# One-hot matmuls for the token list, layer 1's weight transposes moved behind the experts, no clears on Pool

### What is the reference?

```python
x = layernorm(x + L0_attn(x, q_kernel, k_kernel, v_kernel, out_kernel))
x = layernorm(x + L0_ffn(x, ...))     # shared expert + routed expert
x = layernorm(x + L1_attn(x, W_qkv, b_qkv, W_out, b_out))
x = layernorm(x + L1_ffn(x, ...))

def L0_ffn(x):                        # x: 2048 tokens x 256, 8 experts, 512 wide
    logits = x @ router_w.T
    top_vals, top_idx = top_k(logits, 1)
    scores = sigmoid(top_vals at top_idx, -inf elsewhere)
    xr = x[None] * scores.T[:, :, None]
    gate, up = split(einsum('eth,ehf->etf', xr, gate_up_proj))
    routed = einsum('etf,efh->eth', up * silu(gate), down_proj)
    shared = silu(x @ shared_gate_w) * (x @ shared_up_w) @ shared_down_w
    return shared + routed.sum(axis=0)
```

### What was edited?

The list of tokens by slot no longer goes through DRAM. VectorE splits each slot into a tile number (slot / 128) and a position in the tile, and builds two one-hot arrays in bfloat16: `pos_hot` (128 positions for each of 16 token columns) and `pick` (24 tiles for each column, once times the column number and once times the token's number in the column). Sixteen accumulated matmuls of `pos_hot` by `pick` give both parts of the token number, and VectorE joins them. This step ID now stands between Su1 and Su2 of the last group. The steps Wq0 to Wq2 and Wo0 stand after cL0 of layer 1, evicted by ScalarE instead of VectorE. The ones of `cv_aug` are written by ScalarE at the place of cL0, and only in the half that is read as ones; the rows of ones in `ck_stack` are loaded by a DMA. Pool has neither the scatter nor the two memsets.

```diff
--- before.py
+++ after.py
@@ -78,8 +78,8 @@
 -Sg1 -R0 -Sg2 -Sg3 | -Su0 | +T0 | +T1 +T2 -Su1 | -Su2 | -Su3 | -D0 | -D1 |"""
 A_LAST = """.V0 -F0 -F1 | -G0 -F2 | | -F3 | -G1 -P0 -P1 | | -N0 | -N1 | -R0 | | | | | | | |"""
 A_END = """-F0 -F1 =Sg0 -G0 -F2 -F3 =Sg1 -G1 -P0 =Sg2 =Sg3 =Su0 -P1 =Su1 =Su2 -N0 =Su3 =D0 -N1 -R0 =D1 RK0 -Sg0 -Sg1
--Sg2 -Sg3 -Su0 -Su1 -Su2 -Su3 -D0 -D1 ID0 Wq0 Wq1 Wq2 Wo0"""
-C_START = """Wb0 Wat0 Wat1 Wat2 Wu0 Wul0 Wu1 Wul1 Wu2 Wul2 Wu3 Wul3 cL0 Wd0 Wd1 cX0 cL1 Wd2 Wd3 cX1 cQ0 cQ1 cK0 cQ2
+-Sg2 -Sg3 -Su0 -Su1 ID0 -Su2 -Su3 -D0 -D1"""
+C_START = """Wb0 Wat0 Wat1 Wat2 Wu0 Wul0 Wu1 Wul1 Wu2 Wul2 Wu3 Wul3 cL0 Wq0 Wq1 Wq2 Wo0 Wd0 Wd1 cX0 cL1 Wd2 Wd3 cX1 cQ0 cQ1 cK0 cQ2
 cK1 cQ3 cK2 cV0 cK3 cV1 Wdl0 Wdl1 +cL0 Wdl2 +cX0 +cL1 Wdl3 +cX1 m +cQ0 m +cK0 m m +cQ1 m m m m +cK1 m m
 +cQ2 m m m +cK2 m m +cQ3 m m m m +cK3 m m m m m m m m m m m m m m m m m m m m +cV0 m m m m m cM0 +cV1"""
 C_FIRST = """+m | | +m +m | +m | +m +m | +m +m +m +m | +m +m +m | +m +m +m +m +m | +m +m +m +m | +m +m +m | +m +m | +m
@@ -233,7 +233,7 @@
         idxf = place([NT, 1])
         score = place([NT])
         score_e = place([NT])
-        id_row = place([P])
+        iotap = place([P])
         small_at = top[0]
         rs = place([8])
         rs_q = place([8])
@@ -266,6 +266,13 @@
         hh_t = place([2, NF, P])
         yg = place([2, C])
         x1_last = place([NC_, S])
+        pos_hot = hh.rearrange("p h n -> p (h n)").bitcast(BF16).rearrange("p (t n) -> p t n", t=TT)
+        pick = sg[:, 0, 0:TT * 24].bitcast(BF16).rearrange("p (t n) -> p t n", t=TT)
+        tile_hot = sg[:, 1, 0:TT * 12].bitcast(BF16).rearrange("p (t n) -> p t n", t=TT)
+        tile_i = xg[:, 0, 0:TT].bitcast(I32)
+        tile_f = xg[:, 0, 32:32 + TT]
+        pos_f = xg[:, 0, 64:64 + TT]
+        id_hi = xg[:, 0, 96:96 + MT]
         assert top[0] <= zone_end, (top[0], zone_end)
 
         x1_of = [x1_t] * (B - 1) + [x1_last]
@@ -296,7 +303,9 @@
 
         top[0] = gu_at
         cq_stack = place([2, NH, S], BF16)
+        k_one_at = top[0]
         ck_stack = place([2, NH, S], BF16)
+        k_one_rows = arena[STACK:STACK + 2, k_one_at:top[0]]
         assert top[0] <= dn_at
         top[0] = dn_at
         cv_aug = place([2, NT, NH, 2 * HD])
...
@@ -456,7 +462,8 @@
             for dst, name in ((cosb, "cos"), (sinb, "sin"), (upper, "upper")):
                 sp.dma_start(dst, ins[name]).then_inc(s_const, 16)
             for dst, src in ((w_o, ins["out_kernel"].rearrange("(c p) n -> p c n", p=P)), (tok_id, ins["tok_id"]),
-                             (n_rw[0:E], ins["router_w"]), (iotae, ins["iotae"]), (iotaj, ins["iotaj"])):
+                             (n_rw[0:E], ins["router_w"]), (iotae, ins["iotae"]), (iotaj, ins["iotaj"]),
+                             (iotap, ins["iotap"])):
                 sp.dma_start(dst, src).then_inc(s_small, 16)
             for b in range(1, B):
                 sp.dma_start(x_sb[:, NT * b:NT * b + NT, :], x_rows[b]).then_inc(s_x[b], 16)
@@ -499,8 +506,6 @@
                 sp.wait_ge(xs_ready, b + 1)
                 sp.dma_start(xs_dram[S * b:S * (b + 1), :].rearrange("(t p) c -> p t c", p=P), xs).then_inc(s_xs, 16)
 
-            sp.wait_ge(s_zrow, 1)
-            sp.dma_start(id_dram.rearrange("(j p) a -> j (p a)", p=P), id_row[0:MT, :]).then_inc(s_zero, 16)
             layer0_stacks(0)
             gate_up_load((0, 1, 2))
             layer0_stacks(1)
@@ -517,9 +522,6 @@
             for e in range(E):
                 sp.dma_start(dn[:, e, :, :], ins["down_proj"][e].rearrange("(f p) n -> p f n", p=P)).then_inc(s_dn, 16)
             xs_store(3)
-
-            sp.wait_ge(s_scat, 16 * TT)
-            sp.dma_start(id_row[0:MT, :], id_dram.rearrange("(j p) a -> j (p a)", p=P)).then_inc(s_idr, 16)
 
 
             consumed(sp, ("D", B - 1, 0))
@@ -553,6 +555,7 @@
             sp.wait_ge(y_full, MT)
             for dst, src in ((bv_b, ins["b_qkv"][2 * C:3 * C]), (bo_b, ins["b_out"]), (bd_b, ins["b_down"])):
                 sp.dma_start(dst, src.rearrange("(a n) -> a n", a=1).to_broadcast([P, C])).then_inc(s_bias, 16)
+            sp.dma_start(k_one_rows, ins["bf16_ones"]).then_inc(kones, 16)
 
             for step in c_steps:
                 n, b, i = step
...
@@ -694,15 +697,13 @@
                     flat = onehot.rearrange("p t e -> p (t e)")
                     products(step, [((P, 0, P), [(upper, flat)]), ((P, P, 2 * P), [(ones, flat)])])
                 elif n == "ID":
-                    pe.wait_ge(s_idr, 16)
-                    transposes(step, [(0, id_row[0:MT, :], ident[0:MT, 0:MT], P)])
-                elif n == "Wq":
-                    pe.wait_ge(s_proj, 32)
-                    transposes(step, [(P * (2 * r + c), n_qkv[:, 2 * i + r, cols(c)], ident, P)
-                                for r in range(2) for c in range(2)])
-                elif n == "Wo":
-                    transposes(step, [(P * (2 * r + c), n_o[:, r, cols(c)], ident, P)
-                                for r in range(2) for c in range(2)])
+                    dst = take(pe, step)
+                    for t in range(TT):
+                        if t % (TT // 2) == 0:
+                            pe.wait_ge(hot_ready, t // (TT // 2) + 1)
+                        last = nc.tensor.matmul(dst[:, 0:48], pos_hot[:, t, :], pick[:, t, :], start=(t == 0),
+                                                stop=(t == TT - 1))
+                    last.then_inc(full_of(step), 1)
 
 
             def xg_turn(j, half, n, i):
@@ -746,7 +747,7 @@
             pe.wait_ge(experts_ready, 1)
             pe.wait_ge(s_gu, 16 * E)
             pe.wait_ge(s_dn, 16 * E)
-            for last in (("Wq", 0, 1), ("Wq", 0, 2), ("Wo", 0, 0)):
+            for last in (("Su", B - 1, NF - 1), ("D", B - 1, 0), ("D", B - 1, 1)):
                 consumed(pe, last)
             e0 = expert(0)
             xg_turn(0, 0, 0, 0)
@@ -778,7 +779,14 @@
             pe.wait_ge(s_nat, 16 * 10)
             for step in c_steps:
                 n, b, i = step
-                if n == "Wat":
+                if n == "Wq":
+                    pe.wait_ge(s_proj, 32)
+                    transposes(step, [(P * (2 * r + c), n_qkv[:, 2 * i + r, cols(c)], ident, P)
+                                for r in range(2) for c in range(2)])
+                elif n == "Wo":
+                    transposes(step, [(P * (2 * r + c), n_o[:, r, cols(c)], ident, P)
+                                for r in range(2) for c in range(2)])
+                elif n == "Wat":
                     pieces = ([(P * c, n_ua[:, c, :], ident, RANK) for c in range(2)] if i == 0 else
                               [(P * r, n_da[:, 4 * (i - 1) + r, :], ident, RANK) for r in range(4)])
                     transposes(step, pieces)
@@ -838,7 +846,8 @@
                     k = head0 * B + headc * b + i
                     if i == 0:
                         pe.wait_ge(s_m, 32 * (b + 1))
-                        pe.wait_ge(kones, 1)
+                        pe.wait_ge(kones, 16)
+                        pe.wait_ge(v_ones, 1)
                     for g in range(4):
                         h = 4 * hg + g
                         if g % 2 == 0:
@@ -967,13 +976,24 @@
 
             for step in c_steps:
                 n, b, i = step
-                if n == "Wu":
+                if n in ("Wq", "Wo"):
+                    dst = w1_qkv[:, :, 2 * P * i:2 * P * (i + 1)] if n == "Wq" else w1_o
+                    src = filled(act, step).rearrange("p (r c n) -> p r c n", r=2, c=2)
+                    nc.scalar.activation(dst.rearrange("p c (r n) -> p r c n", r=2), src, copy).then_inc(free_of(step), 1)
+                elif n == "Wu":
                     c, half = i // 2, i % 2
                     nc.scalar.activation(w_up[:, c, 512 * half:512 * half + 512], filled(act, step), copy)\
                       .then_inc(free_of(step), 1)
                 elif n == "Wd":
                     nc.scalar.activation(w_dn[:, 2 * i:2 * i + 2, :].rearrange("p r n -> p (r n)"), filled(act, step), copy)\
                       .then_inc(free_of(step), 1)
+                elif n == "cL" and b == 0 and i == 0:
+
+                    act.wait_ge(y_full, MT)
+                    for r in range(2):
+                        last = nc.scalar.activation(cv_aug[:, r, :, :, HD:2 * HD].rearrange("p t h d -> p (t h) d"),
+                                                    ones[:, 0:NT * NH].unsqueeze(2).to_broadcast([P, NT * NH, HD]), copy)
+                    last.then_inc(v_ones, 1)
                 elif n in ("cX", "cG", "cN"):
                     dst = {"cX": c_x_t, "cG": c_a_t, "cN": c_x3_t}[n]
                     src = filled(act, step).rearrange("p (t c n) -> p t c n", t=2, c=2)
...
@@ -1219,6 +1238,24 @@
                     link(nc.vector.tensor_tensor(rank, rank, onehot, ALU.mult))
                     link(nc.vector.tensor_reduce(slotf, rank, AX.X, ALU.add))
```

(52 more changed lines are left out.)

### Where does the old version spend its time?

The page is one execution under the profiler, slowest core; times in us unless marked ns, Lnnn a source line. Parts: engine busy times, 40 slices in busy tenths (PEclk is TensorE's granted clock), DMA queues, the critical chain, the costliest instruction groups (busy, mean ns, idle before and its releaser), DMA issues. The chain is left out here.

```text
span 957.4 us, 12102 instructions
## 1 busy us (share of the span) xinstructions
PE 815.9 (85%) x4084; PEld 438.9 (46%) x4085; DVE 466.6 (49%) x1317; ACT 372.8 (39%) x591; POOL 131.3 (14%) x129
## 2 busy tenths in 40 slices
PE   4598999999998649999983687979798979979986
PEld 3223435444345336666642334435354544543675
DVE  3721741751436222222246877587745675553263
ACT  3387685875742001111121121644332533246230
POOL 0000000000000611111665010213010100112000
PEclk8699999999999979999975787989899979999989
DMA  6558116025060051111110854002800180000000
GB/s 191 112 168 173 60 61 130 0 64 83 23 219 23 1 162 45 46 47 44 33 55 22 253 161 136 2 2 65 222 1 2 34 253 1 2 1 23 12 12 22
DMA packets 55259, 71.01 MB, mean 74 GB/s; under 512 B 8678, under 2 KB 49592, under 8 KB 53672
## 3 DMA queue, kind: packets, MB, share of 16 engines
q1 hardware_dynamic: 52824, 65.22, 24.8%
q0 software_dynamic: 2384, 5.12, 2.0%
HBM read 46.45 MB, written 23.74 MB: 73 GB/s over the span
## 5 line engine op out<-in xcount | busy, mean ns | idle before, releaser
L607 PE MATMUL ps<-arena 128*128 128x256 f32 (+5 forms) x1084 | 335.6, 459 | 16.2 <-ACT arena L980 4.3
L607 PEld LDWEIGHTS ps<-arena 128*128 128x128 f32 (+1 forms) x1084 | 203.8, 198 | 107.4 <-issue 67.7
L922 ACT ACTIVATE arena<-ps 128x1024 f32<-128x1024 f32 x128 | 124.0, 1026 | 40.8 <-PE ps L641 40.7
L599 PE MATMUL ps<-arena 128*128 128x128 f32 (+4 forms) x430 | 71.6, 311 | 74.5 <-DVE arena L1070 32.2
L1335 DVE TENSOR_REDUCE arena<-ps 128x1 f32<-128x512 f32 (+3 forms) x176 | 101.2, 636 | 43.4 <-PE ps L826 42.6
L1003 ACT ACTIVATE arena<-ps 128x1024 f32<-128x1024 f32 (+3 forms) x128 | 83.3, 705 | 86.4 <-PE ps L847 86.1
L599 PEld LDWEIGHTS ps<-arena 128*128 128x128 f32 (+4 forms) x430 | 56.4, 158 | 97.2 <-DVE arena L1070 36.0
L722 PE MATMUL ps<-arena 128*128 x184 | 86.6, 593 | 1.2 <-DVE arena L1239 1.2
L1436 POOL TENSOR_SCALAR_AFFINE_SELECT arena<-arena 128x512 f32<-128x512 f32 x64 | 43.2, 675 | 288.2 <-ACT arena L1003 288.1
L641 PE MATMUL ps<-arena 96*128 96x512 bf16 x256 | 71.9, 394 | 12.6 <-DMA arena<-parts_dram 9.8
L824 PE MATMUL ps<-arena 96*128 96x128 bf16 (+3 forms) x256 | 65.5, 315 | 11.6 <-DVE arena L1335 7.0
(11 more groups left out here) (135 smaller groups left out, 757.0 us busy)
## 6 DMA issues: line engine op xcount, KB each, us to landing
arena<-stacks_dram SPq DMA_DIRECT2D x16, 768.0 KB, 6.6
arena<-in_gate_up_proj SPq DMA_DIRECT2D x8, 1024.0 KB, 8.8
arena<-parts_dram SPq DMA_DIRECT2D x48, 128.0 KB, 4.3
stacks_dram<-arena SPq DMA_DIRECT2D x16, 384.0 KB, 3.0
arena<-in_down_proj SPq DMA_DIRECT2D x8, 512.0 KB, 9.3
stacks_dram<-arena SPq DMA_DIRECT2D x16, 256.0 KB, 3.2
parts_dram<-arena SPq DMA_DIRECT2D x8, 384.0 KB, 4.2
yg_dram<-arena SPq DMA_DIRECT2D x23, 128.0 KB, 1.7
```

Of the source, the lines that this page charges most:

```text
L599: last = nc.tensor.transpose(dst[0:rows, col:col + n], src, idn)
L607: last = nc.tensor.matmul(dst[0:rows, lo:hi], a, w, start=(n == 0), stop=(n == len(pairs) - 1))
L922: nc.scalar.activation(probs[:, 2 * p:2 * p + 2, :], ps[:, 2 * p:2 * p + 2, :], ACT.Exp)\
```

### How long did it take before?

| What | us |
|---|---|
| three timed runs: median (lowest to highest) | 959.66 (957.38 to 961.69) |
| the profiled execution's own time | 959.16 |
| its span | 957.4 |
| busy: PE, DVE, ACT, POOL | 815.9, 466.6, 372.8, 131.3 |
| stretch 328 to 350: PE busy, granted clock | 3.97, 0.61 |
| stretch 374 to 480 (experts): PE busy, granted clock | 106.00, 1.00 |
| stretch 500 to 515: PE busy, POOL busy, granted clock | 0.10, 12.08, 0.50 |
| VectorE's L1060 for the second half of the same tokens, at 516.73 | 0.17 |
| last store of `xs_dram` issued at | 305.3 |

### What happened to the run time?

The kernel now needs 3.2% less time.

The changed kernel took 928.99 us (median of four runs, 928.60 to 930.34) beside 959.38 us of the kernel before (four runs): a ratio of 0.9678, 95% interval 0.9664 to 0.9692. The profiled execution's span fell from 957.4 to 928.2 us, 29.2 us less.

A forecast was written before the change was run, and what follows sets the result against it. The prediction took TensorE's standing still at two places, before the experts and at layer 1's first layernorm, as what the change acts on. 959.7 - 19.4 - 11.2 + 2 = 931 us; it predicted 930 us, 923 to 938.

The forecast's parts named there:

- 21.4 us go between the shared products and the experts: Between layer 0's last shared-expert products and the first expert tile: of TensorE's 22.2 us, all but 0.8 us go.
- 0.8 us for handing over a bank: Before the first expert tile: what stays of the 22.2 us once list wait, weight loads and transposes are gone.
- VectorE's one-hots cost 2 us before the last products: Ahead of the last Su products: one-hot building and 16 narrow matmuls start them about 2 us later, net saving 19.4 us.
- 11.7 us go at the layernorm, less 0.5 us for moved work: Layer 1's first layernorm: without Pool's memset 11.7 us go; moved transposes and ScalarE's ones cost perhaps 0.5 us.
- 2 us of waits for gathers behind the raw loads: At the first gathers: layer 1's raw loads now overlap them, so 2 us were allowed for waits.
- the clock sags less after shorter idle times, which pulls slightly lower: TensorE's clock: should sag less after shorter idle times, pulling the time slightly below the 931 us sum; no size given.
- The fear itself: First gathers: 4 MB of raw loads starve them for 20 us; with another cause for the long VectorE operation, about 965 us; slower 0.01.

### Why was the prediction right?

The prediction said 930 us, 923 to 938, with two waits removed; the kernel took 929.0 us. Both named causes are the measured ones. Single terms missed by one to three microseconds in both directions, and that the sum came within 1 us is in part luck: it had 2 us for waits that did not come, and lacked terms that together made 1.3 us.

**The main cause.** The changed kernel is 30.9 us faster because TensorE stands still less at two places. First, the stretch between the last shared products of layer 0 and the first expert tile fell from 22.24 to 1.74 us: the token list no longer makes a way through DRAM (13.5 us of wait), and layer 1's projection weights (3.0 us of wait, 3.7 us of transposes, 1.7 us until the last copy) no longer stand in front of the experts. Second, at layer 1's first layernorm, Pool's 13.75 us memset of two rows no longer holds a VectorE operation on 128x2 elements for 11.9 us. With the list and the transposes alone (memsets kept) the kernel took 941.05 us beside 963.74 (22 us less); with the memsets alone taken away 950.52 us beside 962.42 (11.7 us less).

**Point: 21.4 us go between the shared products and the experts.** That was the whole 22.2 us less 0.8 us for handing over a bank. Measured 20.5. The timeline has 1.74 us there, VectorE's copy of the last shared product and the turn to the next engine. In the kernel before TensorE also waited 1.74 us for a copy ahead of its first tile, so this could have been read. (The 22.24 us are those of one trace; in two kernels that leave this stretch as it was, and change only the memsets, it was 23.2 and 23.5 us.) What the prediction did not say is that the 22.2 us were two links in series, and that cutting one leaves what the other makes TensorE wait for. With the one-hots alone 12.03 us were left, as TensorE waited 6.62 us for the weights' load, part of which had run in the list wait's shadow: 8.9 us gained in all. With the transposes moved alone 22.19 us were left and the ratio was 1.000 (0.9983 to 1.0018), as TensorE waited for the first gather's flight (6.5 us) where the weights had been. Together they gave 22.2 us. The prediction was for the change as a whole, so the sum was not hurt.

**Point: VectorE's one-hots cost 2 us before the last products.** Measured 1.8. The two halves of 1,024 columns took 2.36 us (2.5 expected), the three operations of 384 took 1.4 us (1.7 expected), the 16 narrow matmuls 0.56 us.

**Point: 11.7 us go at the layernorm, less 0.5 us for moved work.** Measured 11.8 in the two traces, from VectorE's last expert copy to the turning of the normed rows: 27.94 us before, 16.13 after. With the memsets alone taken away it was 15.75 us, so the memset was worth 12.2 us and the moved transposes cost 0.4. That the memset is the cause was only inferred from two overlapping rows; it is now shown. With a memset of the same bytes in half as many elements, which took 6.92 us and not 13.75, the VectorE operation ended 0.03 us after it, 5.65 us long instead of 11.90. The Trainium skill, SBUF — State Buffer, section "Who interferes with whom", states that a GpSimd instruction and a VectorE one of the tensor_scalar kind can need the same port pair, which the first to start keeps for its whole instruction. The traces agree on the hold; that it is the ports is the page's account, as no row shows a port. In the kernel before, VectorE ran three operations under the memset (498.33 to 512.08 us) ahead of the held one:

```profile
498.42 0.68 DVE L1300 TENSOR_TENSOR arena<-arena 128x512 f32<-128x512 f32 x1
499.13 0.75 DVE L1049 BATCH_NORM_STATS2 arena<-arena 128x6 f32<-128x256 f32 x2
499.92 0.25 DVE L1052 BATCH_NORM_AGGREGATE arena<-arena 128x2 f32<-128x6 f32 x2
```

The tensor_tensor, the batch-norm statistics and the aggregation took what they took for the second half of the same tokens, without a memset beside them (0.69, 0.75 and 0.25 us). The first tensor_scalar stood until the memset ended.

**Point: 2 us of waits for gathers behind the raw loads.** The prediction said that layer 1's raw loads now overlap the first gathers. This step failed: the first two gathers were issued at 321.5 and 322.9 us, and the raw loads only from 333.06 us, when the last shared bank was free, so the two did not meet. Later gathers did meet them, but they were issued well ahead, the third at 334.70 us for a use at 343.32. The slowest of all 23 took 6.3 us to land, where the median is 2.9, and no instruction waited for any. (The raw loads come to 3.3 MB by the profile's list of DMAs; the prediction said 4.) The fear itself was sound for another order: with the list still late, gathers and raw loads were in flight together and the gather took 6.5 us from issue to use; with the loads issued after the gathers it took 2.8 us and that kernel was 5.5 us faster than the kernel before (ratio 0.9943, 0.9913 to 0.9973), where the same order with the loads issued at once gained nothing. The Trainium skill, DMA: Bandwidth & Descriptors, section "Issuing engines are not separate DMA queues", says that DMAs of all issuing engines run on the same 16 DMA engines and interleave; the two runs agree, 6.5 against 2.8 us, with gathers from Pool's queue and loads from SyncE's.

**Point: the clock sags less after shorter idle times, which pulls slightly lower.** This is not borne out. From the turned normed rows to the end the changed kernel was 2.8 us shorter (439.7 us beside 442.5), with a granted clock of 0.93 where it had been 0.91. But the kernel with the one-hots alone took 439.4 us for that part, also at 0.93, though TensorE had still waited 16.5 us for the norm; and the one with the list and the transposes together, at 0.91, took 440.2. Over all eight kernels the part took 439.4 to 442.8 us, and the shorter wait does not sort them.

At the first expert tile the clock pulled the other way: eight products took 5.19 us instead of 3.70, with the granted clock at 0.50 from 336 to 338 us after a wait of 1.74 us and one of 0.62. With the memsets put back, the same waits stood there and the same eight products took 3.70 us. Two kernels that leave all of this as it was before (the memsets away, and the memset with half as many elements) took 5.39 us. So this fall does not come from the change, and what decides it in one execution and not in the other stays open. The same two kernels reached the copy of the counts at the end of layer 0 at 308.14 and 308.34 us, where the trace of before has 306.21 and that of the changed kernel 308.80, and the end of the experts at 491.83 and 491.73 us, where before has 486.96. One code thus differs by nearly 5 us there from one execution to the next, and single rows of this size can't be laid to the change. The terms +2.6, +1.5 and -2.8 us of the two traces were in no sum of the prediction; that the 2 us for gathers stood about where they fell is luck.

### What carries over to other kernels?

A wait that the profile names is the last of several that run side by side: before it is priced, look at what was in flight in its shadow, and at what the issuing engine had queued behind it, for that becomes the next wait. Here the one-hot list alone gave 8.9 us, the moved transposes alone 0, and both together 22. Two traces also differ by what no edit made: lay a third, of a kernel that leaves the stretch as it was, beside them before a few microseconds are explained. An operation whose length is far from that of its twin a few rows on (11.90 us against 0.17) is a held one; lay the other engines' long instructions beside it and see whether the ends agree.

### What did the runs show of the hardware?

A memset on Pool went by its elements in each partition, and not by its bytes or by the number of partitions: 2x16,384 bfloat16 took 13.75 us, the same bytes as 2x8,192 float32 took 6.92, and 128x4,096 float32 took 3.53, 0.84 to 0.86 ns for each element of a partition. The hold of the 13.75 us memset on VectorE fell on a 128x2 tensor_scalar (11.90 us beside 0.17) and spared a 128x512 tensor_tensor (0.68 us) that ran in the same microseconds. A scatter of 16 columns of token numbers cost Pool about 1.27 us for each one and 29.4 us from the first issue (312.03) to the turning of the list (341.39), where ten operations on VectorE and 16 matmuls of 0.56 us in all give the same list in 6.9 us, from 314.33 (slots ready) to 321.22.

The trace after, in short stretches (start and end, length, busy us of PE, PEld, DVE, ACT and POOL with their instructions, granted clock, DMA share, GB/s), shows the fall that was not expected:

```profile
332.00:334.00 2.00, 0.26 (x3) 0.01 (x1) 0.69 (x1) 0.00 (x0) 0.00 (x0) 1.00 0.00 0
334.00:336.00 2.00, 1.38 (x3) 0.69 (x4) 0.42 (x1) 0.00 (x0) 0.94 (x1) 0.67 0.59 172
336.00:338.00 2.00, 2.00 (x4) 0.91 (x3) 0.00 (x0) 0.00 (x0) 0.00 (x0) 0.50 1.09 373
338.00:340.00 2.00, 2.00 (x5) 0.81 (x5) 0.00 (x0) 0.60 (x1) 0.00 (x0) 0.98 1.11 359
```

The clock was at its higher level, 2.4 GHz, through the short wait up to 334 us, fell to 1.2 GHz between 334 and 336 us, when TensorE was working again, and was back from about 338.
